# Reordering the ramp and halving the group norm in a fused attention and RWKV kernel

### What is the reference?

```python
# layer 0: input x, context ctx
xn = (input - mu) * rsqrt(var + EPS) * gamma + beta          # mu, var over (C, S) of a sample
q = Wq @ xn + bq ; k, v = Wkv @ context + bkv                # 8 heads of 64
att = softmax((q * scale) . (k * scale)) ; x = input + Wo @ (att . v) + bo
# layer 1
xa = _ln(x) ; sx = shifted(xa) - xa                           # the token before, minus this one
t = tanh((xa + sx * maa_x) @ maa_w1)                          # the "low" product
m = einsum('blfd,fdc->blfc', t, maa_w2)                       # five mixes w, k, v, r, g
xw, xk, xv, xr, xg = (xa + sx * (maa_j + m_j) for each j)
w = exp(-exp(time_decay + tanh(xw @ decay_w1) @ decay_w2))
r, k, v = xr @ Wr.T, xk @ Wk.T, xv @ Wv.T ; g = silu(xg @ Wg.T)
def step(s, inp):
    a = k_l[..., :, None] * v_l[..., None, :]
    out = einsum('bhs,bhst->bht', r_l, faaaa * a + s)
    return a + w_l[..., None] * s, out
y = group_norm_per_head(outs) * gn_w + gn_b
x = x + y * g @ Wo.T
xc = _ln(x) ; sxc = shifted(xc) - xc
x = x + sigmoid((xc + sxc*fmaa_r) @ fWr.T) * (square(relu((xc + sxc*fmaa_k) @ fWk.T)) @ fWv.T)
```

### What was edited?

On the start: the variance matmul and two fillers go ahead of the fold, the fillers behind the bias fold go from 6 to 2, and both halves of the folded weights are taken by ScalarE. In the ramp of layer 1: VectorE takes both key differences ahead of adding the value's token, TensorE makes the second pair's mixes directly behind the low product, without fillers, the first key tile is projected by pair as the value was, GpSimd adds the receptance token by channel tile, the g mix goes ahead of the receptance projection, and ScalarE makes the first decay before it takes the first key. In the tail: the second channel tile's square, variance, logarithm, scaling and gating go by halves of 128 tokens, each half has its own closing output matmul, the four fillers ahead of the output product are gone, and the fillers ahead of the two turns of the second norm go from 5 and 2 to 8 and 7.

```diff
...
@@ -432,8 +431,6 @@
         nc.vector.tensor_tensor(spread[:, :], offset[:, :], offset[:, :], ALU.mult).then_inc(gn_offsets, 1)
         dve.wait_ge(gn_offsets, 2)
         nc.vector.tensor_tensor(spread[:, :], spread[:, :], var, ALU.add).then_inc(gn_offsets, 1)
-        dve.wait_ge(qk_folded, 1)
-        nc.vector.tensor_scalar(wqk[:, :, 1, :], qk_fold[1], SCALE, None, ALU.mult).then_inc(wqk_by_dve, 1)
         dve.wait_ge(gn_rstd, 1)
         nc.vector.tensor_scalar(gn_scale[:, :], rstd[:, :], par0("gamma"), None, ALU.mult).then_inc(gn_affine, 1)
         dve.wait_ge(gn_affine, 1)
@@ -554,7 +551,8 @@
         act.wait_ge(gn_log, 1)
         nc.scalar.activation(rstd[:, :], rstd[:, :], ACT.Exp, scale=-0.5).then_inc(gn_rstd, 1)
         act.wait_ge(qk_folded, 1)
-        nc.scalar.activation(wqk[:, :, 0, :], qk_fold[0], ACT.Copy, scale=SCALE).then_inc(wqk_by_act, 1)
+        for h in range(2):
+            nc.scalar.activation(wqk[:, :, h, :], qk_fold[h], ACT.Copy, scale=SCALE).then_inc(wqk_ready, 1)
         act.wait_ge(qq_bias_ready, 2)
         def exps(g, h):
@@ -627,20 +625,21 @@
         nc.tensor.matmul(block_mean, block, moments[:, :, 0], start=True, stop=True).then_inc(gn_means, 1)
         shared.keep_clock(nc, turned[1], 2)
+        pe.wait_ge(gn_offsets, 3)
+        nc.tensor.matmul(block_var, block, spread[:, :], start=True, stop=True).then_inc(gn_vars, 1)
+        shared.keep_clock(nc, turned[1], 2)
+
         pe.wait_ge(loaded0[1], 16)
         for v in range(HP):
             for h, copy in HALF_PAIRS:
                 ins = nc.tensor.matmul(qk_fold[h][HALF[copy], v, :], wq[HALF[h], v, :], wk[HALF[h], v, :],
                                        start=True, stop=True)
         ins.then_inc(qk_folded, 1)
-
-        pe.wait_ge(gn_offsets, 3)
-        nc.tensor.matmul(block_var, block, spread[:, :], start=True, stop=True).then_inc(gn_vars, 1)
         for v in range(HP):
             for rows in HALF:
                 ins = nc.tensor.matmul(bias_fold[rows, v, :], wk[:, v, :], bq[:, v, :], start=True, stop=True)
         ins.then_inc(bias_folded, 1)
-        shared.keep_clock(nc, turned[1], 6)
+        shared.keep_clock(nc, turned[1], 2)
         def wait_taken(kind, n):
...
@@ -854,7 +852,10 @@
     ruk_bank, gate_bank = [bank[5], bank[5]], [bank[6], bank[7]]
     decay_in_psum = [by_sample(banks[4][:, c * T:(c + 1) * T]) for c in range(CT)]
     v_banks = [bank[2], bank[3]]
-    var_bank = [banks[5][:, 0:T], banks[5][:, T:2 * T]]
+    var_bank = [banks[5][:, 0:T], banks[5][:, T:T + P], banks[4][:, 0:P]]
+    TOKENS = [slice(0, P), slice(P, T)]
+
+    PARTS = [(0, slice(0, T)), (1, TOKENS[0]), (1, TOKENS[1])]
     output_bank = [bank[2], bank[3]]
     key_bank, receptance_bank = [bank[4], bank[5]], [bank[0], bank[1]]
@@ -917,9 +918,10 @@
         sp.wait_ge(S["stored"], 16 * TT)
     def gpsimd(pool):
-        pool.wait_ge(S["mix_difference"], difference_count("r", None))
-        x = tiles_by_sample(xj[SRC["r"]][:, :, :])
-        nc.gpsimd.tensor_tensor(x, x, N1.xa[:, :, :, 1:L + 1], ALU.add).then_inc(S["r_mixed"], 1)
+        for c in range(CT):
+            pool.wait_ge(S["mix_difference"], difference_count("r", None, c))
+            x = by_sample(xj[SRC["r"]][:, c, :])
+            nc.gpsimd.tensor_tensor(x, x, N1.xa[:, c, :, 1:L + 1], ALU.add).then_inc(S["r_mixed"], 1)
         def products_with_k(n):
             c = STEPS[n][0]
@@ -981,9 +983,9 @@
             .then_inc(N1.affine_done, 1)
         low_inputs(nc, dve, shared, 1)
         mix_difference("v", 1, 0)
-        add_token("v", 0)
         for c in range(CT):
             mix_difference("k", c, 0)
+        add_token("v", 0)
         add_token("k", 0)
         for name in BY_PAIR:
             for c in range(CT):
@@ -1048,17 +1050,17 @@
                                          a[:, n, :, :].rearrange("p b l -> p (b l)"), 0.0,
                                          ALU.mult, ALU.add).then_inc(S["state_ready"], 1)
-        def group_norm(c, part):
-
+        def group_norm(n, part):
+            c, tokens = PARTS[n]
             if part == 0:
-                dve.wait_ge(S["group_rstd"], c + 1)
-                nc.vector.scalar_tensor_tensor(yd[:, c, :], y[c], shared.gn_half[:, 0, c:c + 1],
-                                               rstd[:, c, :], ALU.mult, ALU.mult).then_inc(S["scaled"], 1)
+                dve.wait_ge(S["group_rstd"], n + 1)
+                nc.vector.scalar_tensor_tensor(yd[:, c, tokens], y[c][:, tokens], shared.gn_half[:, 0, c:c + 1],
+                                               rstd[:, c, tokens], ALU.mult, ALU.mult).then_inc(S["scaled"], 1)
             if part == 1:
-                dve.wait_ge(S["scaled"], c + 1)
+                dve.wait_ge(S["scaled"], n + 1)
                 dve.wait_ge(S["gate_ready"], c + 1)
-                nc.vector.scalar_tensor_tensor(yd[:, c, :], yd[:, c, :], shared.gn_half[:, 1, c:c + 1],
-                                               g[:, c, :], ALU.add, ALU.mult).then_inc(S["gated"], 1)
+                nc.vector.scalar_tensor_tensor(yd[:, c, tokens], yd[:, c, tokens], shared.gn_half[:, 1, c:c + 1],
+                                               g[:, c, tokens], ALU.add, ALU.mult).then_inc(S["gated"], 1)
         v_low(0)
         for c in range(CT):
...
@@ -1193,8 +1195,8 @@
             nc.scalar.activation(g[:, c, :], gate_bank[c], ACT.Tanh, scale=0.5).then_inc(S["gate_tanh"], 1)
         take_high_v(0)
+        decay(0)
         take("k", 0)
-        decay(0)
         take("v", 0)
         take("r", 0)
         copy_spread(3)
@@ -1209,16 +1211,28 @@
         copy_spread(12)
         gate_tanh(1)
-        for c in range(CT):
+        def square(n):
+            c, tokens = PARTS[n]
             act.wait_ge(S["rs_summed"], (c + 1) * HS)
-            nc.scalar.activation(sq[:, c, :], y[c], ACT.Square).then_inc(S["squared"], 1)
-            if c == 0:
-                act.preload_act_table_set("natural_log_exp_and_others")
-            act.wait_ge(S["group_var"], c + 1)
-            nc.scalar.activation(rstd[:, c, :], var_bank[c], ACT.Ln, bias=shared.eps[:, 0:1])\
+            nc.scalar.activation(sq[:, c, tokens], y[c][:, tokens], ACT.Square).then_inc(S["squared"], 1)
+
+        def group_rstd(n):
+            c, tokens = PARTS[n]
+            act.wait_ge(S["group_var"], n + 1)
+            nc.scalar.activation(rstd[:, c, tokens], var_bank[n], ACT.Ln, bias=shared.eps[:, 0:1])\
                 .then_inc(S["group_log"], 1)
-            act.wait_ge(S["group_log"], c + 1)
-            nc.scalar.activation(rstd[:, c, :], rstd[:, c, :], ACT.Exp, scale=-0.5).then_inc(S["group_rstd"], 1)
+            act.wait_ge(S["group_log"], n + 1)
+            nc.scalar.activation(rstd[:, c, tokens], rstd[:, c, tokens], ACT.Exp, scale=-0.5)\
+                .then_inc(S["group_rstd"], 1)
+
+        square(0)
+        act.preload_act_table_set("natural_log_exp_and_others")
+        group_rstd(0)
+        square(1)
+        square(2)
+        group_rstd(1)
+        group_rstd(2)
+
         def affine(b, c):
             act.wait_ge(N2.turned, CT * b + c + 1)
@@ -1280,25 +1294,22 @@
                                        start=ci == 0, stop=ci == CT - 1)
             ins.then_inc(S["decay_low"], 1)
-        def project_v(pair):
-            pe.wait_ge(S["v_mixed"], pair + 1)
-            if pair == 0:
-                pe.wait_ge(N1.affine_done, 2 * CT)
-            tokens = PAIR_TOKENS[pair]
+        def project_first(name, pair):
+
+            pe.wait_ge(S[name + "_mixed"], pair + 1)
+            pe.wait_ge(N1.affine_done, 2 * CT)
+            pe.wait_ge(S["low_tanh"], 2 * PAIRS - 1)
+            to, tokens = {"k": k_bank, "v": v_bank}[name][0], PAIR_TOKENS[pair]
             for ci in range(CT):
-                ins = nc.tensor.matmul(v_bank[0][:, tokens], W["Wv"][:, ci, tile(0)], xj[SRC["v"]][:, ci, tokens],
+                ins = nc.tensor.matmul(to[:, tokens], W["W" + name][:, ci, tile(0)], xj[SRC[name]][:, ci, tokens],
                                        start=ci == 0, stop=ci == CT - 1)
             if pair == 1:
-                ins.then_inc(S["v_product"], 1)
+                ins.then_inc(S[name + "_product"], 1)
         def project(name, c):
-            if (name, c) == ("k", 0):
-                pe.wait_ge(S["k_mixed"], PAIRS)
             if (name, c) == ("r", 0):
-                pe.wait_ge(S["r_mixed"], 1)
-
-            if (name, c) == ("k", 0):
-                pe.wait_ge(S["low_tanh"], 2 * PAIRS)
+                pe.wait_ge(S["r_mixed"], CT)
+
             if (name, c) == ("k", 1):
                 pe.wait_ge(S["k_taken"], 1)
             if (name, c) == ("v", 1):
@@ -1341,6 +1352,8 @@
             c, t = STEPS[n]
             if at == 0:
+                pe.wait_ge(S["mix_difference"], difference_count("k", 1))
+            if at == 1:
                 pe.wait_ge(S["mix_difference"], difference_count("r", None))
             if at >= VRING:
```

(77 more changed lines are left out.)

### What did one profiled run look like?

One profiled execution on the slowest core, in us unless ns is written; L12 is line 12 of the kernel. 1 busy time (PEld: TensorE's weight loads), 2 busy tenths in 40 slices (PEclk: granted clock), 3 DMA queues, 4 the chain that ended last, 5 costly groups with the idle time before them and its releaser, 6 DMA issues.

```text
span 123.0 us, 2652 instructions; the slowest of 8 cores (121.4 to 123.7 us)
## 1 busy us (share of the span) xinstructions
PE 108.1 (88%) x933; PEld 72.1 (59%) x937; DVE 88.1 (72%) x212; ACT 69.1 (56%) x212; POOL 48.1 (39%) x102
## 2 busy tenths in 40 slices
PE   6799699999999999979979989789988999876990
PEld 2266555666665656455547536347776798434890
DVE  0366846868688758599597596867799999368633
ACT  4022776888888788796998744153432154415530
POOL 0000345284744348757758000032789782000000
PEclk9999999999999999999999999999999999999599
DMA  3946999400000000000000000000000000000002
GB/s 79 259 134 175 364 279 334 162 8 0 3 5 0 0 0 8 0 0 0 8 0 0 5 0 0 0 0 0 0 3 5 0 0 0 0 0 0 0 0 85
DMA packets 1980, 5.89 MB, mean 48 GB/s; under 512 B 432, under 2 KB 1584, under 8 KB 1840
## 3 DMA queue, kind: packets, MB, share of 16 engines
q1 hardware_dynamic: 1680, 5.40, 14.6%
q10 hardware_dynamic: 288, 0.33, 1.0%
HBM read 5.47 MB, written 0.26 MB: 47 GB/s over the span
## 4 chain that ended last, share of the span: by engine, by line
PE 54%; DVE 23%; ACT 8%; issue 7%; DMA 3%; POOL 2%; DVEq 0%; ACTq 0%
PE psum L692 9%; PE psum L732 8%; PE psum L712 5%; ACT probs L568 5%; PE psum L143 4%; DVE neg_max L456 3%; PE psum L672 3%; PE psum L1358 3%; DMA X<-x_dram 3%; PE psum L662 3%; DVE s L1047 3%; PE psum L1247 2%; PE psum L1430 2%; PE psum L1437 2%; DVE xj L969 2%
## 5 line engine op out<-in xcount | busy, mean ns | idle before, releaser
L388 POOL TENSOR_SCALAR probs<-probs,recip 128x256 f32<-128x256 f32 x64 | 29.7, 481 | 25.9 <-DVE recip L462 25.9
L568 ACT ACTIVATE probs<-psum,neg_max 128x256 f32<-128x256 f32 x64 | 29.7, 477 | 2.4 <-DVE neg_max L456 2.3
L456 DVE TENSOR_REDUCE neg_max<-psum 128x4 f32<-128x1024 f32 x16 | 19.5, 1219 | 2.2 <-PE psum L692 2.2
L732 PE MATMUL psum<-pT,z 128*64 128x256 f32 x128 | 17.2, 391 | 1.7 <-DVE pT L486 1.5
L692 PE MATMUL psum<-cd,qq 64*128 64x256 f32 x128 | 18.0, 397 | 0.4 <-ACT qq L577 0.2
L143 PE MATMUL psum<-idle 128*128 128x512 bf16 x45 | 12.9, 415 | 2.8 <-ACT probs L568 1.2
L732 PEld LDWEIGHTS psum<-pT,z 128*64 128x64 f32 x128 | 8.0, 136 | 9.9 <-issue 5.4
L943 POOL TENSOR_TENSOR rs<-r,s 128x256 f32<-128x256 f32 x15 | 11.5, 771 | 4.7 <-DVE s L1047 2.7
L568 ACT ACTIVATION_READ_ACCUMULATOR probs<-psum,neg_max 128x1 f32 x64 | 13.3, 208 | 0.0
L692 PEld LDWEIGHTS psum<-cd,qq 64*128 64x128 f32 x128 | 11.9, 186 | 2.1 <-issue 0.7
L712 PEld LDWEIGHTS psum<-ident,probs 64*128 64x128 f32 x256 | 9.4, 138 | 6.0 <-issue 5.6
(11 more groups left out here) (145 smaller groups left out, 168.7 us busy)
## 6 DMA issues: line engine op xcount, KB each, us to landing
params_sb<-params_dram SPq DMA_DIRECT2D x1, 3888.0 KB, 15.0
cd<-ctx_dram SPq DMA_DIRECT2D x2, 256.0 KB, 6.1
params_sb<-params_dram SPq DMA_DIRECT2D x1, 322.5 KB, 6.4
params_sb<-params_dram ACTq DMA_DIRECT2D x1, 260.0 KB, 4.2
X<-x_dram SPq DMA_DIRECT2D x1, 256.0 KB, 3.6
out_dram<-X SPq DMA_DIRECT2D x2, 128.0 KB, 1.7
params_sb<-params_dram ACTq DMA_DIRECT2D x1, 65.0 KB, 3.3
state_sb<-state_dram SPq DMA_DIRECT2D x1, 32.0 KB, 1.8
```

The source lines that it names most:

```text
L388: nc.gpsimd.tensor_scalar(row, row, recip[:, s, n:n + 1], 1.0, ALU.mult, ALU.mult)\
L456: nc.vector.tensor_reduce(neg_max[:, g % 2, :], both_scores(g), mybir.AxisListType.X, ALU.max, negate=True)\
L568: nc.scalar.activation(probs[:, g % PROBS, h, q, :], scores(g, h)[:, q * C:(q + 1) * C], ACT.Exp, bias=neg_max[:, s, n:n + 1], accum_out=s ...
L732: ins = nc.tensor.matmul(acc[m % 2][HALF[h]], z[:, m, k, 2 * v + h, :], pT[:, g % 2, h, k, :], start=v == 0 and k == 0, stop=v == HP - 1 a ...
```

### What were the times without the change?

| what | value |
|---|---|
| time, median of 3 runs | 126.41 us (125.7 to 126.92) |
| the profiled execution | 125.7 us |
| spans of its 8 cores | 121.4 to 123.7 us |
| the core of the rows below (core 2) | span 123.7 us |
| page (a core of span 123.0): PE / DVE / ACT / POOL busy | 88% / 72% / 56% / 39% |
| chain that ended last, shares: PE / DVE / ACT / issue / POOL | 54% / 23% / 8% / 7% / 2% |
| core 2, TensorE granted clock, 9.0 to 11.4 us / 13 to 16 us | 0.50 / 1.00 |
| core 2, granted clock in every listed stretch from 104 to 121 us | 1.00 |
| core 2, weights for the query and key fold landed, from the chain | at 7.0 us |
| core 2, chain: first key product / receptance sum on GpSimd | 1.13 us / 1.19 us |

### Did it help?

New time over old: 0.9548, so faster.

The changed kernel takes 120.66 us (median of 4 runs, 120.58 to 120.72) against 126.44 us (median of 4 runs, 125.7 to 126.92) for the kernel before; the ratio is 0.9548, with a 95% interval from 0.9501 to 0.9594. That is 5.78 us less. The time is that of the slowest core, so the first view to read is the one of spans and granted clocks.

A forecast was written before the change was run, and what follows sets the result against it. It took one chain hopping between engines to bound start and tail, and VectorE, waiting for TensorE, the middle. Savings of 2.3, 1.6 and 0.9 us made 126.4 - 4.8 = 121.6 us, range 120.0 to 123.8.

The forecast's parts named there:

- the sum of 4.8 us: Whole kernel: start 2.3, middle 1.6 and tail 0.9 us saved, taking 126.4 to 121.6 us.
- The start, predicted 2.3 us: Up to the first products: they start near 9.0 instead of 11.37 us; counted as 2.3 us.
- The first step: Start: six fillers run to 11.43 us though the input is there by about 9.8; with two, products start near 9.0.
- less of the half clock: Start: the filler closes the idle gap ahead of the fold, so less half clock is expected; no size of its own.
- The second step: Start: the variance matmul runs at 6.2 instead of behind the fold, so the normalisation finishes about 1 us earlier.
- The middle, predicted 1.6: Ramp of layer 1: earlier mixes, early half key and halved receptance sum, carried on by the scan loop; 1.6 us.
- The 1.0 for mixes directly behind the low product: Middle: the second pair's mixes follow the low product ending at 77.76; VectorE now takes the first at 79.57; 1.0 us.
- The 0.7: Middle: half the key done early and GpSimd's receptance sum cut in two add perhaps 0.7 us.
- the scan loop would pass the lead on: Middle: VectorE's scan loop behind the ramp carries its gain on, counted as 1.6 us.
- The tail, predicted 0.9: Tail: half-width work from the square to the first residual saves about 1.1 us, fillers may cost 0.2; count 0.9.
- The strongest way to a loss: Start and tail: slow-clock early products, 0.43 us tail fillers delaying turns some 3 us; near 127; slower 0.04, within 1% 0.08.

### Why was the prediction right, and where its sum was not?

The forecast was 121.6 us in a range of 120.0 to 123.8; measured were 120.66 us, from 126.44. Direction and range held, but the sum of 4.8 us was made of wrong sizes, and that it came this near is in part luck.

**Main cause.** Two causes of about equal size carry the gain of 5.78 us. First, in the ramp of layer 1 VectorE and TensorE wait less for each other, on every core: with that ramp alone put back the changed kernel took 122.72 us, 2.06 us more. Second, single cores no longer run far behind the others: with only the clock-keeping matmuls (fillers) of the kernel before moved and lengthened it took 124.58 instead of 126.77 us, 2.2 us less. Much of that goes with falls of TensorE's clock to 1.2 GHz: in 13 of the 15 runs of the kernel before for which every core's clock is known, some core's mean clock was 0.991 or less, in the four of the changed kernel none was under 0.996. But in 5 of those 15 runs the slowest core itself shows 0.996 or more (one had a span of 125.4 us at 1.000). No trace of these five is kept, so what slowed that core is open, and the clock's share of the 2.2 us is not measured by itself. The new tail, with the group norm halved, adds 0.7 to 0.8 us (121.36 and 121.45 us with the old tail, where the clock held) and the start's order 0.4 to 0.6 (121.02 and 121.29 us with the old start, where the clock held). These add to 5.4 to 5.7 us.

**The start, predicted 2.3 us, had the wrong reason.** The slowest core did gain 2.0 us to its first products (11.37 to 9.39), close to the forecast. The prediction had two steps there: the products stand in line behind six fillers, and the normalised input comes earlier when the variance matmul no longer waits behind the fold. The first step failed. It was read from a core whose granted clock was 0.50 from 9.0 to 11.4 us, so that the six fillers took 2.74 us. On a core at full clock they took 1.47 us and ended about when the normalised input came, and it was that input that released the products' weight load; the products started at 9.05 before and 9.06 after the change, and over the seven cores at full clock 0.3 us earlier on average. By an estimate from these rows, 1.3 of the 2.0 us (2.74 less 1.47) were the price of a clock that had fallen on one core, which the prediction named only in passing ("less of the half clock"). The second step held: the normalised input starts at 8.64 instead of 9.41 us, with its own data 0.65 us later. The falls went with late weights: with the old start put back, the two cores that idled 0.82 and 0.85 us for their weights ahead of the fold fell, and the six that idled 0.70 us or less there did not.

**The middle, predicted 1.6, was 2.1 us.** The 1.0 for mixes directly behind the low product was right: the second pair's first difference gained 3.21 - 2.13 = 1.08 us on its neighbour in the chain. The 0.7 was put on the wrong edits, the early half of the key and the halved sum on GpSimd. What carried it was an edit the prediction left out: the g mix now runs while GpSimd adds the receptance token, where before the receptance projection went first and made TensorE wait 0.53 us, with the mix of 1.13 us behind it. Swapping just these two back cost 0.79 us, and TensorE waited 0.51 us for GpSimd although its sum was still cut in two. What is left for the early key, the halved sum and the order of the decay is 2.06 - 1.08 - 0.79 = 0.2 us; none of them was run alone, so how they share it is open. That the scan loop would pass the lead on was right: 4.25 us at its third step, 4.23 at its end.

**The tail, predicted 0.9, gave 0.8 us on the work.** Two halves cost more than one whole on VectorE (0.35 us per half against 0.48) and on ScalarE (0.37 and 0.35 us for the logarithm against 0.47), and still the first half reaches the output product earlier, while the second runs behind it: from the square to that product core 2 took 2.40 instead of 3.19 us. The Trainium skill, page "VectorE: DVE Perf Modes", section "The TRN2 errata — SBUF-src ops pay a fixed extra latency per instruction", says that for operations that read SBUF many small tiles pay a cost once per instruction; the trace agrees with VectorE's gating, which reads SBUF and took 0.35 us at half width against 0.48.

**The strongest way to a loss, early products on a slow clock and tail fillers at 0.43 us each, did not come.** The seven tail fillers shown ahead of the first turn took 1.67 us, 0.24 us each, and the first turn waited for VectorE's normalised rows, not for them.

**What the sum lacked** was that the time is a maximum over eight cores. It was built on one core's rows, and that core had fallen at the start; another had lost its clock in the tail of the same execution, as these stretches of cores 0 and 6 of the kernel before show (granted clock 1.00 and 0.57):

```profile
113.00:117.00 4.00, 3.99 (x27) 3.63 (x28) 3.26 (x11) 3.13 (x6) 0.00 (x0) 1.00 0.00 0
...
113.00:117.00 4.00, 4.00 (x18) 3.64 (x18) 2.54 (x9) 2.38 (x4) 0.00 (x0) 0.57 0.00 0
```

A core that keeps its clock gained about 3.5 us (die medians 122.2 to 118.7 and 122.1 to 118.5); the other 2.3 us of the time came from the slowest core joining the rest.

### What carries over to other kernels?

Read the clock of every core before pricing a stretch from the slowest one: a row from a core at half clock prices the clock, not the order. Where the time is the slowest of eight cores, an idle gap after which one core in eight loses its clock costs the whole kernel, and here a few fillers placed in the gap bought it back (2.2 us); a new order without the added fillers kept the clock too. When one engine waits for a slow helper, look first for independent work to put in front of the wait: that swap alone brought 0.8 us, while the cheaper helper did not remove the wait.

### What was not expected of the hardware?

The falls at the start came after short gaps, and late. The three cores traced there had idled 0.82, 0.85 and 1.05 us ahead of the fold; a core with two gaps of 0.62 and 0.75 us in the same stretch kept its clock. On the core with 0.85 us the granted clock was still 0.87 on average from 7.0 to 9.0 us and 0.50 from 9.0 to 11.4, while TensorE was busy again with the fold and then with nothing but fillers. So six fillers behind the fold did not prevent the fall; in the kernel before, with the same number of fillers split around the fold, no core fell in four runs. The length of the gap alone does not decide: in one of those four, a core that idled 0.97 us a step earlier, ahead of the block-mean matmul and with four fillers between that and the fold, kept its clock.

The granted clock of the records does not show every slow stretch. In the kernel with fillers taken out, core 6 got its input late, so that its first statistics started at 6.21 us, and TensorE idled 1.69 us; its score matmuls, then core 0's of the same execution:

```profile
13.98 2.07 PE L689 MATMUL psum<-cd,qq 64*128 64x256 f32 x8
```

```profile
10.30 1.13 PE L689 MATMUL psum<-cd,qq 64*128 64x256 f32 x8 [0.20 <-ACT qq L575]
```

Core 6's stretch reads a granted clock of 1.00 all the same:

```profile
12.00:16.00 4.00, 4.00 (x19) 2.87 (x20) 0.97 (x2) 0.95 (x2) 0.00 (x0) 1.00 0.87 220
```

The same eight matmuls took 2.07 against 1.13 us. Core 6 had been slow from its first instructions, with ten idle matmuls in 4.45 us at a recorded 1.00, as core 0 had; core 0's fold took 0.70 us, core 6's, behind the gap, still 1.14. The Trainium skill, page "TensorE: Matmul & The Clock Gate", section "Part 1: The HAM clock gate (the "warmup" mystery)", warns that such clock events have been seen to be unreliable on trn2; these rows agree, so the durations of equal matmuls are the check. Of the 4.5 us that core 6 needed more than core 0, 1.8 are the late input (statistics at 6.21 against 4.37 us), and the rest was there by 20 us, while its matmuls were slow (fillers at 19.93 against 15.32 us).
